# Rotary attention and the recurrent layer of a two-layer decoder in one unrolled stage: q for four batches at once, v packed for one output block, recurrent steps between the batches, a tail in four parts

### Which function is being tuned?

```python
# L1_xattn: 16 heads of 8, rotary position, keys and values from ctx_1024
q = (x @ Wq.T + bq).reshape(16, 128, 16, 8); q = q * cos + rotate_half(q) * sin
k, v = ...                       # the same from ctx (k turned too)
scores = einsum('bqhd,bkhd->bhqk', q / sqrt(8), k)
out = einsum('bhqk,bkhd->bqhd', softmax(scores), v).reshape(16, 128, 128) @ Wo.T + bo
x = layernorm(x + out)
# L1_ffn: a recurrence over the 16 batches; all 128 rows are carried side by side
def step(c, xt):
    ft = sigmoid(xt @ wf.T + c @ uf.T + bf)
    it = sigmoid(xt @ wi.T + c @ ui.T + bi)
    gt = tanh(xt @ wc.T + c @ uc.T + bc)
    return ft * c + it * gt
c_final = scan(step, c0, x)
h = tanh(x @ wo.T + c_final @ uo.T + bo)
return layernorm(x + h)
```

### What does the change do?

Rope attention leaves the shared function, and one new function without hardware loops does rope attention and the recurrence. q is made for four batches in products of 512 columns. v is laid in groups 136 wide and read with a stride of 128, so that the four groups accumulate into one block of 128 columns in PSUM, and the output product has one part with a weight of 128 columns. The transpose of x, the gates and the new state of recurrent step i are put at fixed places in the batches i+2 and i+3 of attention. All gates use tanh (sigmoid(a) = (1 + tanh(a/2)) / 2), with the state kept doubled and the recurrent weights halved once by six small ScalarE operations in the alignment stage. The output product of the last layer with x and its bias is accumulated in the four score banks, the state's part is added at the end, and tanh, residual, layer norm and store go by parts; VectorE, ScalarE and GpSimd share them. The attention functions of the other two kinds lose their rope branches and are else the same. Core of the diff (removed functions, semaphore lists and rope branches left out):

```diff
+        for name in ("L1_ffn_uf", "L1_ffn_ui", "L1_ffn_uc", "L1_ffn_uo"):
+            act.activation(self.weights[name][:, :], self.weights[name][:, :], ACT.Copy, scale=0.5)\
+               .then_inc(self.led, 1)
+        for name in ("L1_ffn_bf", "L1_ffn_bi"):
+            act.activation(self.weights[name], self.weights[name], ACT.Copy, scale=0.5).then_inc(self.led, 1)
...
+def rope_stage(nc, x_all, consts, weights, recurrent, out):
+    G, dh = 4, 8
+    LAST = NB + 3
+    WIDE = 4 * 136
+    def items_of(b):
+        quad = (b + 2) // 4 if (b + 2) % 4 == 0 and 0 <= b + 2 < NB else None
+        early, late = [[] for _ in range(4)], [[] for _ in range(4)]
+        if quad is not None:
+            early[0].append(("xt", quad))
+        if 0 <= b - 1 < NB:
+            late[1].append(("y", b - 1))
+        if quad is not None:
+            late[1].append(("qa", quad))
+        if 0 <= b - 2 < NB:
+            early[2].append(("rt", b - 2))
+            late[2].append(("ra", b - 2))
+        if quad is not None:
+            early[3].append(("qb", quad))
+        if 0 <= b - 2 < NB:
+            late[3].append(("rb", b - 2))
+        return early, late
...
+        xT, qT, qr = sb("xT", [P, SPAN]), pair("qT", [P, SPAN]), sb("qr", [P, 2, SPAN])
+        kT, v = pair("kT", [P, 4, P]), pair("v", [P, WIDE])
+        prob, probT = pair("prob", [P, SPAN]), pair("probT", [P, SPAN])
...
+            def _(sp):
+                for c in range(4):
+                    sp.wait_ge(applied[c], 2)
+                    sp.dma_start(chunk(out, c), chunk(x_all, c)).then_inc(out_done, 16)
+                sp.wait_ge(out_done, 64)
...
+                    if k == "xt":
+                        for u in range(4):
+                            b = 4 * i + u
+                            mm = pe.transpose(m[:, u * P:(u + 1) * P], x_all[:, b * D:(b + 1) * D],
+                                              consts["ident"])
+                    elif k in ("qa", "qb"):
+                        pe.wait_ge(moved["xt"], i + 1)
+                        w = weights["wq"] if k == "qa" else weights["wq_turned"]
+                        mm = pe.matmul(m[:, :], w, xT[:, :], start=True, stop=True)
+                    elif k == "y":
+                        pe.wait_ge(o_moved, i + 1)
+                        mm = pe.matmul(m[:, 0:P], oT[:, :], weights["wo"], start=True, stop=True)
+                    elif k == "rt":
+                        pe.wait_ge(done, i + 1)
+                        mm = pe.transpose(m[:, 0:P], x_all[:, i * D:(i + 1) * D], consts["ident"])
+                    else:
+                        pe.wait_ge(moved["rt"], i + 1)
+                        pe.wait_ge(c_ready, i + 1)
+                        for u, n in enumerate((0, 1) if k == "ra" else (2,)):
+                            at = slice(u * P, (u + 1) * P)
+                            pe.matmul(m[:, at], recurrent["w"][n], rT[:, i * P:(i + 1) * P],
+                                      start=True, stop=False)
+                            mm = pe.matmul(m[:, at], recurrent["u"][n], c_state[i % 2][:, :],
+                                           start=False, stop=True)
+                    mm.then_inc(made[k], 1)
...
+                    for u in range(2):
+                        r = 32 * (g + u)
+                        pe.matmul(psc[g + u][:, :], qT[b // 4 % 2][r:r + 32, b % 4 * P:(b % 4 + 1) * P],
+                                  kT[b % 2][r:r + 32, :, :], start=True, stop=True).then_inc(scores_made, 1)
+                def outputs(c):
+                    if c == 0:
+                        pe.wait_ge(prob_ready, NB * G)
+                    pe.matmul(psc[c][:, :], consts["ones"][0:1, :],
+                              recurrent["bo"][0:1, :].rearrange("p (o d) -> p o d", o=1)
+                              .broadcast_to([1, 4, D]), start=True, stop=False, skip_group_check=True)
+                    for m in range(4):
+                        b = 4 * c + m
+                        pe.wait_ge(moved["rt"], b + 1)
+                        pe.matmul(psc[c][:, m * D:(m + 1) * D], rT[:, b * P:(b + 1) * P],
+                                  recurrent["wo"], start=False, stop=False, skip_group_check=True)
...
+                for b in range(-2, LAST):
+                    early, late = items_of(b)
+                    for g in range(G):
+                        t = b * G + g
+                        bs = b + (g + 2) // G
+                        if g % 2 == 0 and 0 <= bs < NB:
+                            scores(bs, (g + 2) % G, t + 2)
+                        for k, i in early[g]:
+                            item(k, i)
+                        bv, gv = b - (g == 0), (g - 1) % G
+                        if 0 <= bv < NB:
+                            if gv == 0:
+                                pe.wait_ge(zeros_ready, 2)
+                                pe.wait_ge(kv_ready, 2 * bv + 2)
+                                wait(pe, o_moved, bv)
+                            pe.wait_ge(probT_ready, bv * G + gv + 1)
+                            for n in range(4):
+                                mm = pe.matmul(po[32 * n:32 * n + 32, 0:P],
+                                               v[bv % 2][:, gv * P + n * 32:gv * P + n * 32 + 32],
+                                               probT[gv % 2][:, n * P:(n + 1) * P], start=gv == 0,
+                                               stop=gv == G - 1, skip_group_check=True)
+                            mm.then_inc(pv_made, 1)
+                        if 0 <= b < NB:
+                            pe.wait_ge(norm_ready, t + 1)
+                            wait(pe, probT_ready, t)
+                            for n in range(4):
+                                mm = pe.transpose(ppt[:, n * P:(n + 1) * P], prob[g % 2][:, n * P:(n + 1) * P],
+                                                  consts["ident"])
+                            mm.then_inc(prob_turned, 1)
+                        for k, i in late[g]:
+                            item(k, i)
+                        if b == NB and g < 3:
+                            outputs(g)
+                outputs(3)
+                pe.wait_ge(c_ready, NB + 1)
+                for c in range(4):
+                    for m in range(4):
+                        mm = pe.matmul(psc[c][:, m * D:(m + 1) * D], c_state[0][:, :], recurrent["uo"],
+                                       start=False, stop=True, skip_group_check=True)
+                    mm.then_inc(sums_made, 1)
...
+                        if g == 0 and 0 <= b - 3 < NB:
+                            act.wait_ge(made["rb"], b - 2)
+                            act.activation(gates[:, 2, :], bank_of("rb", b - 3)[:, 0:P], ACT.Tanh,
+                                           bias=recurrent["bias"][2]).then_inc(moved["rb"], 1)
+                        if g == 0 and quad is not None:
+                            act.wait_ge(made["xt"], quad + 1)
+                            wait(act, made["qb"], quad)
+                            act.activation(xT[:, :], bank_of("xt", quad)[:, :], ACT.Copy)\
+                               .then_inc(moved["xt"], 1)
+                        if g == 2 and 0 <= b - 2 < NB:
+                            i = b - 2
+                            act.wait_ge(made["rt"], i + 1)
+                            act.activation(rT[:, i * P:(i + 1) * P], bank_of("rt", i)[:, 0:P], ACT.Copy)\
+                               .then_inc(moved["rt"], 1)
+                        if g == 3 and 0 <= b - 2 < NB:
+                            i = b - 2
+                            act.wait_ge(made["ra"], i + 1)
+                            for n in range(2):
+                                ins = act.activation(gates[:, n, :], bank_of("ra", i)[:, n * P:(n + 1) * P],
+                                                     ACT.Tanh, bias=recurrent["bias"][n], scale=0.5)
+                            ins.then_inc(moved["ra"], 1)
+                        if 0 <= b < NB:
+                            act.wait_ge(prob_turned, t + 1)
+                            wait(act, pv_made, t - 1)
+                            act.activation(probT[g % 2][:, :], ppt[:, :], ACT.Copy).then_inc(probT_ready, 1)
+                for c in range(4):
+                    act.wait_ge(sums_made, c + 1)
+                    act.activation(chunk(last_z, c), psc[c][:, :], ACT.Tanh).then_inc(tanh_ready, 1)
+                act.preload_act_table(ACT.Abs_reciprocal_sqrt)
+                for h in range(2):
+                    bs = slice(8 * h, 8 * h + 8)
+                    act.wait_ge(last_step, 6 * h + 1)
+                    act.activation(rough[:, bs], var[:, bs], ACT.Abs_reciprocal_sqrt).then_inc(rough_ready, 1)
+                    act.wait_ge(last_step, 6 * h + 6)
+                    for b in range(8 * h, 8 * h + 8):
+                        if h == 1 and b % 2 == 0:
+                            continue
```

(118 more changed lines are left out.)

308 lines of the change are left out of this document (154 added, 154 removed).

### Where does the old version spend its time?

How to read it: one execution, slowest core, us unless ns; L and a number is a source line. 1 busy time by engine, 2 the same in 40 slices (tenths; PEclk the granted TensorE clock), 3 DMA queues, 4 the chain that set the end, 5 groups by cost and what they waited for, 6 DMA issues and landing times. The chain is left out here.

```text
span 1264.0 us, 26731 instructions
## 1 busy us (share of the span) xinstructions
PE 996.6 (79%) x8080; PEld 743.3 (59%) x8080; DVE 751.9 (59%) x1885; ACT 706.2 (56%) x2726; POOL 360.2 (28%) x803
## 2 busy tenths in 40 slices
PE   3999999986300248999969999999999689888673
PEld 2777777764200236777747777777777345444363
DVE  3555454454867875343344777777777366777635
ACT  3766666664300131111127999999999276677533
POOL 2222232330000065000000345444454524454400
PEclk9999999998755578999978999999999766778987
DMA  6500000001442020000000000000000000000000
GB/s 203 129 2 0 1 0 0 0 2 34 72 62 67 0 68 1 1 1 0 0 0 2 2 2 0 0 0 0 0 0 2 1 1 1 0 0 0 1 1 33
DMA packets 23400, 21.64 MB, mean 17 GB/s; under 512 B 5008, under 2 KB 21424, under 8 KB 22544
## 3 DMA queue, kind: packets, MB, share of 16 engines
q1 hardware_dynamic: 17296, 17.01, 5.3%
q10 hardware_dynamic: 6048, 3.95, 1.7%
HBM read 16.74 MB, written 4.22 MB: 17 GB/s over the span
## 5 line engine op out<-in xcount | busy, mean ns | idle before, releaser
L409 ACT ACTIVATE plain_prob<-plain_psc,plain_negmax 128x128 f32<-128x128 f32 x512 | 183.5, 397 | 0.0
L409 ACT ACTIVATION_READ_ACCUMULATOR plain_prob<-plain_psc,plain_negmax 128x1 f32 x512 | 122.2, 239 | 0.0
L1267 ACT ACTIVATE moe_act<-moe_a 128x512 f32<-128x512 f32 x48 | 28.7, 597 | 147.0 <-PE moe_g L1208 147.0
L447 DVE TENSOR_REDUCE plain_negmax<-plain_psc 128x4 f32<-128x512 f32 x128 | 87.8, 687 | 13.3 <-PE plain_psc L265 13.1
L409 ACT ACTIVATE rope_prob<-rope_psc,rope_negmax 128x128 f32<-128x128 f32 x256 | 91.3, 390 | 5.5 <-DVE rope_negmax L447 5.5
L439 DVE TENSOR_TENSOR plain_prob<-plain_prob,plain_share 128x512 f32<-128x512 f32 x128 | 91.0, 711 | 4.4
L409 ACT ACTIVATE causal_prob<-causal_psc,causal_negmax 128x128 f32<-128x128 f32 x256 | 91.1, 386 | 1.6 <-DVE causal_negmax L447 1.6
L421 ACT ACTIVATE plain_probT<-plain_ppt 128x512 f32<-128x512 f32 x128 | 78.6, 614 | 18.7 <-PE plain_ppt L349 18.5
L349 PE MATMUL plain_ppt<-const_f_sb,plain_prob 128*128 128x128 f32 x512 | 84.3, 288 | 0.2
L421 ACT ACTIVATE causal_probT<-causal_ppt 128x512 f32<-128x512 f32 x64 | 38.9, 607 | 64.5 <-PE causal_ppt L349 64.5
L292 PE MATMUL plain_pmm<-plain_xT,w_L_attn_w_qkv 128*128 128x128 f32 x512 | 73.4, 289 | 1.5 <-ACT plain_xT L371 1.5
(11 more groups left out here) (354 smaller groups left out, 2509.9 us busy)
## 6 DMA issues: line engine op xcount, KB each, us to landing
w_L_ffn_c_fc<-in_L_ffn_c_fc_dram SPq DMA_DIRECT2D x1, 1536.0 KB, 10.7
w_L_attn_w_qkv<-in_L_attn_w_qkv_dram SPq DMA_DIRECT2D x1, 1536.0 KB, 6.3
x_all<-in_x_dram SPq DMA_DIRECT2D x4, 256.0 KB, 7.6
w_L_attn_w_qkv<-in_L_attn_w_qkv_dram SPq DMA_DIRECT2D x1, 1024.0 KB, 11.0
ctx_all<-in_ctx_dram SPq DMA_DIRECT2D x1, 1024.0 KB, 5.1
ctxT_all<-in_ctx_T_dram SPq DMA_DIRECT2D x1, 1024.0 KB, 7.0
dist_dram<-dtw_a SPq DMA_DIRECT2D x8, 128.0 KB, 2.5
out_dram<-x_all SPq DMA_DIRECT2D x1, 1024.0 KB, 3.9
```

The source lines that it names most:

```text
L409: ins = act.activation(prob[ge % 2][:, n * P:(n + 1) * P], psc[ge % 4][:, n * P:(n + 1) * P], ACT.Exp, bias=negmax[:, ge % 4, n:n + 1], ac ...
L447: dve.tensor_reduce(negmax[:, gm % 4, :], psc[gm % 4][:, :].rearrange("p (h k) -> p h k", h=4), AX.X, ALU.max, negate=True).then_inc(max_r ...
L1267: act.activation(act_a[u][:, :], up[u][0][:, :], ACT.Silu)\
```

### How fast was the old version?

| | |
|---|---|
| median of three runs | 1265.03 us (1250.94 to 1266.21) |
| the profiled execution, its own time and its span | 1265.8 us, 1264.0 us |
| instructions | 26731 |
| busy PE, PEld, DVE, ACT, POOL | 79%, 59%, 59%, 56%, 28% of the span |
| granted TensorE clock, mean | 0.886 |

### What happened to the run time?

Faster: a run takes 3.0% less time than it did.

The changed kernel takes 1224.49 us (median of four runs, 1213.47 to 1225.45) against 1260.2 us for the kernel before (median of four, 1250.94 to 1266.21). The ratio is 0.9703 with a 95% interval of 0.9614 to 0.9792: faster, by about 36 us. The profiled execution took 1224.05 us.

What follows compares the result with a forecast made beforehand. It took a batch to be bound by the round of TensorE, ScalarE and VectorE, no engine alone. It summed 1265 - 62 (end) + 24 (last step, tail) - 11 (batches) + 2 (start) = 1218 us, between 1196 and 1240 us.

Steps and rivals of the forecast that it cites:

- What leaves the path: End of kernel: 62.2 us of transposes, sixteen steps and undivided tail go; about 5 us last step and 19 us tail replace them.
- the divided tail: End of the kernel, after the last recurrent step: output work split into parts, estimated at 19 us.
- The start: Ahead of rope attention's first scores: four batches must be turned first, costing some 2 us more.
- The batches: Rope attention loop: added products paid for by leaner ones, 11.5 to 10.8 us a batch, 11 us less over 15.5.
- the unrolled order: Rope attention batches: expected to shorten the waits a little, bringing a batch to 10.8 us.
- the stated risk: Rope attention batches: denser order keeps TensorE at clock 0.50, about 14 us a batch, time about 1268 us; no separate chance given.
- the point: Whole kernel: forecast time of 1218 us, with chance 0.88 for faster by over 2%.

### Why the prediction came out, and where its reasoning missed

**Main cause.** The sixteen recurrent steps left the end of the kernel. Behind attention they are a chain of 2.11 us a step that no other work fills. Set between the batches of attention a step costs about 0.6 us a batch at a granted clock of 1.00 (the last four batches took 35.7 us with the steps and 33.2 us without), which is some 10 us for sixteen (an estimate) in place of 34 us. With the steps alone put back behind attention the kernel took 1266.5 us against 1224.5 us: 42 us, more than the whole gain of 36 us over the 1260.2 us of the kernel before. These 42 us have two parts. In the traces of that pair the path behind the last batch is 32.7 us longer for the chain, and the batches are 10 us slower because the granted clock fell. With idle products where the steps' products had stood, the kernel with the chain behind took 1252.3 us: by these times some 28 us are the chain, less what the steps cost between the batches, and 14 us what the clock had cost.

**What leaves the path: right in the sum.** The prediction took the 62.2 us from the transposes of the recurrence to the end off the path and put 5 us for a last step and 19 us for the divided tail in their place, with the 16.4 us from the last scores to the transposes left as they were. That is 40.4 us from the last pair of scores to the end; the trace shows 39.7 us, against 78.6 us before. Two misses of about 2 us cancel in it: up to the products with the final state it takes 23.2 us (put at 21.4 us), and the tail from there 16.5 us (put at 19 us; it took 21.8 us undivided).

**The start: right in size.** Turning and projecting four batches ahead of the first scores was put at 2 us and measured 2.8 us.

**The batches: the number right by luck, the reason wrong.** The prediction had the added recurrent products paid for by the leaner output product and q. At a granted clock of 1.00 that holds: a step costs about 0.6 us a batch and the packed v gives 0.8 us, and a batch of the old loop takes 10.2 us and one of the new loop 10.4 us in the mean (9.3 to 10.1 us, and 12.4 us in every fourth, where q is made). Then it had 0.7 us a batch gained because "the unrolled order" would "shorten the waits a little": 11 us in all. This step failed. The traces show 10.2 us less from the first scores to the last, but no shorter batch in the loop at the same clock; only the last four, where no q is left to make, gained 2.6 us. The rest came from the clock, which the prediction did not count on: the new loop ran at a mean of 0.87 where the old one ran at 0.76. The two levels are 1.2 GHz (0.50) and 2.4 GHz (1.00), and a batch costs 12 to 15 us at the low one. An estimate: the five slow batches before took 69.9 us, 18.9 us more than at 10.2 us each; the four slow ones after took 54.0 us, 11.7 us more than the same four at the high clock (8.5 and 11.6 us with fillers at the start of the stage, 12.4 and 9.8 us elsewhere in the loop). So some 7 of the 8.7 us that the fifteen batches gained are the clock.

A likely reason, not tested, is that another engine is near its limit at the high clock. The prediction put ScalarE at 9.6 us a batch and compared it with 11.5 us, a mean over both clocks. At 1.00 ScalarE was busy for 9.01 us of a batch of 9.35 us, and before for 31.2 us of 40 us.

**The clock: the stated risk went the other way.** The prediction named as its strongest danger that the denser order would keep TensorE at 0.50. The first batches did run there (13.6 and 13.7 us), but in the new loop the added work holds the clock up. With the steps out of the batches TensorE had less to do, the mean clock fell to 0.68, and the fifteen batches took 170.5 us in place of 160.4 us, although each is about 0.6 us shorter at 1.00. With products that nobody reads put in the steps' places, the clock came back to 0.85, the batches to 159.0 us and the kernel from 1266.5 to 1252.3 us. With filler products over the start of the stage in the changed kernel, the mean clock was 0.97, and it took 1208.8 us. The same direction is described in the Trainium skill, TensorE: Matmul & The Clock Gate, section "What's actually happening": "the default state is throttled, and activity releases the throttle". By that rule, the traces agree: taking the steps' products out brought the loop's mean clock from 0.87 to 0.68, idle products in their places to 0.85, and fillers at the start of the changed kernel's stage to 0.97. Why the new loop ran at a higher mean than the old one, 0.87 against 0.76, is not shown by itself: work, order and start differ there. The same fillers in the kernel before gave nothing in the median (1260.2 against 1257.9 us), where 6 to 15 us had been expected. In its trace the mean clock rose from 0.76 to 0.89 and the fifteen batches became 6.4 us shorter, while the fillers themselves delayed its first scores by 3.0 us; that a net gain is missing stays unexplained in part.

**Why the point was 6 us too low.** The gain was put at 47 us and measured 36 us between medians. In the stage itself the traces show 46.3 us (38.9 and 10.2 us gained, 2.8 us lost), so the sum is right for the pair of traces. Between these two executions 4.2 us of it were lost ahead of the stage, in code that the change leaves alone: 2.9 us of them in a set of 32 gate products that took 6.83 us in one and 3.95 us in the other, from the same starting time. That leaves 42 us. The profiled execution before, 1265.8 us, also lay 5.6 us above the median of its kernel, 1260.2 us with a fourth run, while the one after lay at its median; that leaves 36 us. The forecast was counted down from 1265 us and not from 1260.2 us, and this hid 5 of the 11 us by which the gain was too large.

**The packed v.** It takes 0.8 us off a batch at 1.00, some 12 us over fifteen batches (an estimate). With v and the output product in four blocks the kernel took 1227.8 us, only 3.3 us more, which the scatter of the runs nearly covers; its mean clock in the loop was 0.92 against 0.87.

**Open.** q for one batch at a time, the undivided tail, and the hardware loop in place of the unrolled code were not tried by themselves. The batch in which q is made shows what the four-fold q costs: it has two products of 1.02 us, and the first stands right in front of scores for which VectorE waits 0.74 us. Timeline of the changed kernel:

```profile
1091.12 1.02 PE L1446 MATMUL rope_pmm<-rope_xT,w_L_xattn_Wq 128*128 128x512 f32 x2
...
1092.08 1.13 PE L1471 MATMUL rope_psc<-rope_kT,rope_qT 32*128 32x512 f32 x4
...
1093.24 0.69 DVE L1612 TENSOR_REDUCE rope_negmax<-rope_psc 128x4 f32<-128x512 f32 x1 [0.74 <-PE rope_psc L1471]
...
1096.18 1.02 PE L1446 MATMUL rope_pmm<-rope_xT,w_turned 128*128 128x512 f32 x2
```

### What carries over to other kernels?

A chain of small dependent steps at the end of a kernel can be set between the rounds of a loop whose engines wait for one another: here that was worth some 28 us for the chain and 14 us for the clock that its work held up. Before a loop is judged by its mean, its rounds are to be split by granted clock; work taken from TensorE can give back less than it saves, or even cost time, when the clock falls with it, so that a small saving and a small addition are both to be measured at each level. At the high clock another engine can be the one near its limit, as ScalarE was here. Count a gain from medians, and not from one profiled execution, where runs of the same kernel scatter by 1%.

### What did the runs show of the hardware that was not expected?

- Idle products made a kernel 14 us faster (1266.5 to 1252.3 us) though TensorE was the engine that the others waited for. Without them TensorE stood at 85% and 91% busy in two windows of 10 us at the low clock, and at 74% in one at the high clock: a pair of score products takes 2.08 us at the low one and 1.13 us at the high one, so a higher busy share is not more work done.
- Normalising the probabilities on VectorE took 1.49 us in place of 0.69 us where GpSimd was masking k at the same time. Timeline of the changed kernel, and a second place where VectorE started first:

```profile
1088.77 1.04 POOL L1703 TENSOR_TENSOR rope_kT<-kT_all,const_f_sb 128x512 f32<-128x512 f32 x1
...
1088.86 1.49 DVE L1601 TENSOR_TENSOR rope_prob<-rope_prob,rope_share 128x512 f32<-128x512 f32 x1
...
1111.03 0.77 DVE L1601 TENSOR_TENSOR rope_prob<-rope_prob,rope_share 128x512 f32<-128x512 f32 x1
...
1111.21 1.49 POOL L1703 TENSOR_TENSOR rope_kT<-kT_all,const_f_sb 128x512 f32<-128x512 f32 x1
```

  In the first pair VectorE's instruction starts 0.09 us later and ends 0.54 us after GpSimd's, so it was held up about as long as the other ran on. In the second it starts 0.18 us earlier and takes 0.77 us, and GpSimd's takes 1.49 us in place of 1.04 us: the later one was held up more. The Trainium skill, SBUF — State Buffer, section "Who interferes with whom", has a VectorE instruction with two SBUF inputs contend with a GpSimd instruction that reads SBUF; the trace agrees, with 0.8 us for the first pair.
